# Feeding the mixer's output projection: bias as matmuls, the second read of x later, both weight halves earlier

### Which function is being tuned?

```python
h = layer_norm(gatv2(xn, src, dst, W1s, b1s, W1d, b1d, attn1) + xn, ln1_w, ln1_b)
gnn = layer_norm(gatv2(h, src, dst, Wos, bos, Wod, bod, attno), lno_w, lno_b)
...
# mixer, on the same xn: 12 heads of 64, 256 features
out = (num / den[..., None]).reshape(B, L, DIM)
mix = out @ proj_w.T + proj_b
...
x = x + gnn + mix
x = x + ffn(layernorm(x))
```

### What does the change do?

Before, x was read a second time into `x2`, the two biases (`proj_b` and the layer norm's `lno_b`) were joined and added to it on VectorE, six steps ahead of the projection; the projection's output was then added onto `x2`. After, x is read into `b1` once TensorE has transposed `b1`'s mixer output; the biases enter the projection as two matmuls with one row each, ahead of the 18 of each output tile; the evacuation writes `x2` from PSUM and `b1`. Both halves of the projection's weights are loaded at once when the mixer has used its last weights, and both are split (`weights_hi`, `weights_lo`) before the mixer output's transposes instead of one before and one after. The projection has 20 steps instead of 16, one transposed tile a step instead of up to two; the first step comes one edge tile earlier (67 instead of 68), the last three come after the last edge tile.

```diff
-PROJ_STEPS = 6 + 2 * T
-PROJ_FROM = ET - PROJ_STEPS
+PROJ_STEPS = 5 + 3 * T
+PROJ_FROM = ET - PROJ_STEPS + 3
...
             sp.wait_ge(mix_full, mix_count("v", KC - 1, 0))
             load_half(8)
+            load_half(9)
+
+            sp.wait_ge(tr_full, 3 * T)
             for a, b in PARTS:
-                sp.dma_start(x2[a:b, :, :], x.rearrange("(t p) d -> p t d", p=P)[a:b, :, :]).then_inc(xagain_loaded, 16)
-            sp.wait_ge(mix_full, len(MIX_STEPS))
-            load_half(9)
+                sp.dma_start(b1[a:b, :, :], x.rearrange("(t p) d -> p t d", p=P)[a:b, :, :]).then_inc(xagain_loaded, 16)
             load_logits(1)
...
-                if (kind, r, h) == ("num", KC - 1, 0):
-                    weights_hi([8])
-
+
+            act.wait_ge(mixo_done, T)
+            weights_hi([8, 9])
             for t in range(T):
                 transposed_hi(2, t)
-            act.wait_ge(mixo_done, T)
-            weights_hi([9])
...
-                    elif t >= PROJ_FROM - T - 1:
-                        before_project(t - PROJ_FROM + T + 1)
...
-            def before_project(i):
-
-                if i == 0:
-                    dve.wait_ge(rows_loaded["ln2"], 32)
-                    dve.wait_ge(rows_loaded["proj"], 16)
-                    dve.tensor_tensor(rows[0:P, 3, :], rows[0:P, 3, :], rows[0:P, 1, :], ALU.add).then_inc(bias_joined, 1)
-                    return
-                if i == 1:
-                    dve.wait_ge(bias_joined, 1)
-                    dve.wait_ge(xagain_loaded, 16 * len(PARTS))
-                dve.tensor_tensor(x2[:, i - 1, :], x2[:, i - 1, :], rows[0:P, 3, :], ALU.add).then_inc(x_biased, 1)
-                if i == T:
-                    weights_lo([8])
...
-                if 2 <= i < 5:
-                    for t in range(max(2 * i - 5, 0), 2 * i - 3):
-                        transposed_lo(2, t)
-                elif i == 5:
-                    weights_lo([9])
-                elif 6 <= i < PROJ_STEPS:
-                    q, t = divmod(i - 6, T)
-                    if q == 0:
-                        dve.wait_ge(x_biased, t + 1)
+                elif i < 5:
+                    weights_lo([i + 5])
+                elif i < 5 + T:
+                    transposed_lo(2, i - 5)
+                elif i < PROJ_STEPS:
+                    q, t = divmod(i - 5 - T, T)
+                    dve.wait_ge(xagain_loaded, 16 * len(PARTS))
                     u = 5 * (8 + q) + t
                     dve.wait_ge(mm_full, u + 1)
                     dve.tensor_tensor(x2[:, t, q * HALF:(q + 1) * HALF], ps[0:P, u % 4, 0:HALF],
-                                      x2[:, t, q * HALF:(q + 1) * HALF], ALU.add).then_inc(mm_used, 1)
+                                      b1[:, t, q * HALF:(q + 1) * HALF], ALU.add).then_inc(mm_used, 1)
...
                     if u >= 4:
                         pe.wait_ge(mm_used, u - 3)
+                    if q >= 8:
+                        for r in (3, 1):
+                            pe.matmul(ps[0:P, u % 4, 0:HALF], ones_row[:, :], rows[0:1, r, (q - 8) * HALF:(q - 7) * HALF],
+                                      start=r == 3, stop=False)
                     for k in range(KC):
                         last = mm3(ps[0:P, u % 4, 0:HALF],
                                    lambda s: at[:, s, k, t * P:(t + 1) * P],
-                                   lambda s: wp[q][:, s, k, :], k == 0, k == KC - 1)
+                                   lambda s: wp[q][:, s, k, :], q < 8 and k == 0, k == KC - 1)
```

More of the change, by code:

```diff
@@ L173, in build @@
         fs = sb("fs", [P, T, DX], F32)
+        (wraw8,) = zone([("wraw8", [128, KC, HALF], F32)])
         xt = sb("xt", [128, T * D], F32)
@@ L201, in build @@
             ("hot_s", [EP, G, TP], F16), ("hot_d", [EP, G, TP], F16)])
-        _, mix_w, pmt, v_row, mix_qp, mix_out = zone([
+        _, mix_w, pmt, v_row, mix_out, mix_qp = zone([
             ("under_ring", [P, 2 * G * DX], F32), ("mix_w", [128, 2, KC, 3 * 128], F32),
[L204 to L209, removed]
+            ("pmt", [128, MF], F32), ("v_row", [1, D], F32), ("mix_out", [P, T, MH, MD + 1], F32),
+            ("mix_qp", [128, 2, 2, N], F32)])
+        _, wraw9, wp8, wp9 = zone([
+            ("under_ring2", [P, 2 * G * DX], F32), ("wraw9", [128, KC, HALF], F32),
+            ("wp8", [128, 2, KC, HALF], F32R), ("wp9", [128, 2, KC, HALF], F32R)])
+        wp, wraw = [wp0, wp1] * 4 + [wp8, wp9], [wraw0, wraw1] * 4 + [wraw8, wraw9]
         _, neg = zone([
@@ L227, in build @@
         sb("zone_c", [128, 6 * 6 * INTER + 3 * PIECE + 2 * TP - T * D], F32)
-        (wraw8,) = zone([("wraw8", [128, KC, HALF], F32)])
-        wp, wraw = [wp0, wp1] * 4 + [wp8, wp9], [wraw0, wraw1] * 4 + [wraw8, wraw9]
         b1 = sb("b1", [P, T, D], F32)
@@ L252, in build @@
         z_ready, mul_ready = [sem(f"z_ready{l}") for l in range(2)], [sem(f"mul_ready{l}") for l in range(2)]
-        bias_joined, x_biased = sem("bias_joined"), sem("x_biased")
         z_moved = sem("z_moved")
@@ L1695, in _ @@
                 transposes(2, t, b1)
+            pe.wait_ge(rows_loaded["ln2"], 32)
+            pe.wait_ge(rows_loaded["proj"], 16)
             for q in (8, 9):
```

### What does the profiler show before the change?

One profiled execution on the slowest core, in us unless ns is written; L12 is line 12 of the kernel. 1 busy time (PEld: TensorE's weight loads), 2 busy tenths in 40 slices (PEclk: granted clock), 3 DMA queues, 4 the chain that ended last, 5 costly groups with the idle time before them and its releaser, 6 DMA issues.

```text
span 1347.4 us, 16250 instructions
## 1 busy us (share of the span) xinstructions
PE 1013.8 (75%) x5499; PEld 848.8 (63%) x5499; DVE 943.3 (70%) x1824; ACT 605.6 (45%) x820; POOL 578.2 (43%) x581
## 2 busy tenths in 40 slices
PE   5975555555551688898999999719397998999982
PEld 4973333333330688797778787619256997888872
DVE  6539888888884798644444454386567746999993
ACT  4106555555552898200443434501154125777770
POOL 1026777777772000013777777777300001333330
PEclk9998777877786799899999999958695999999995
DMA  9956777777775760247777767966503118999986
GB/s 325 378 185 191 210 208 208 211 211 211 209 210 150 165 169 1 82 133 253 235 233 232 236 208 203 272 221 182 155 1 128 47 60 352 403 402 404 402 325 186
DMA packets 84843, 289.48 MB, mean 215 GB/s; under 512 B 15970, under 2 KB 37768, under 8 KB 84149
## 3 DMA queue, kind: packets, MB, share of 16 engines
q0 software_dynamic: 34464, 143.72, 35.2%
q1 hardware_dynamic: 46822, 130.71, 28.6%
q10 hardware_dynamic: 3488, 14.16, 2.6%
HBM read 256.92 MB, written 31.62 MB: 214 GB/s over the span
## 4 chain that ended last, share of the span: by engine, by line
PE 48%; POOL 19%; DVE 11%; issue 9%; DMA 8%; ACT 4%; SPq 1%; DVEq 0%; POOLq 0%; ACTq 0%
PE ps L1526 9%; PE ps L1527 9%; PE ps L1528 9%; POOL dense_logits L595 7%; POOL ring_s L583 6%; POOL ring_d L589 6%; PE ps L1659 5%; PE ps L1666 3%; PE ps L1619 2%; DMA xt<-in_x_dram 2%; PE ps L1682 2%; PE ps L1689 1%; DMA ring_d<-table_dst,dst_i 1%; PE ps L1675 1%; DMA dl_b<-dense_logits 1%
## 5 line engine op out<-in xcount | busy, mean ns | idle before, releaser
L583 POOL DMA_INDIRECT ring_s<-table_src,src_i x168 | 174.3, 1038 | 317.6 <-DVE fd_stage L973 255.4
L1582 PE MATMUL ps<-hot_s,hot_d 128*125 128x512 f16 (+1 forms) x840 | 175.4, 373 | 145.0 <-ACT hot_d L714 138.3
L1582 PEld LDWEIGHTS ps<-hot_s,hot_d 128*125 128x125 f16 x840 | 112.2, 173 | 208.4 <-DVE hot_s L1054 152.5
L589 POOL DMA_INDIRECT ring_d<-table_dst,dst_i x168 | 161.1, 959 | 76.4 <-issue 50.6
L595 POOL DMA_INDIRECT dense_logits<-logits,cell_i x168 | 171.1, 1018 | 52.3 <-issue 50.6
L1101 DVE SCALAR_TENSOR_TENSOR ring_d<-ring_s,ps 128x768 f32<-128x768 f32 x84 | 80.0, 952 | 137.7 <-DMA ring_d<-table_dst,dst_i 137.4
L723 ACT COPY ps<-ring_d 128x480 f32<-128x480 f32 x84 | 47.3, 563 | 174.8 <-DMA ring_d<-table_dst,dst_i 167.4
L1526 PE MATMUL ps<-wp,at 128*125 128x384 f32 x300 | 104.8, 349 | 11.5 <-issue 4.4
L623 POOL COPY gather_i<-lst 128x1 int32 (+1 forms) x16 | 7.4, 464 | 227.4 <-DVE lst L1446 135.7
L1527 PE MATMUL ps<-wp,at 128*125 128x384 f32 x300 | 103.6, 345 | 0.0
L1528 PE MATMUL ps<-wp,at 128*125 128x384 f32 x300 | 103.3, 344 | 0.0
(11 more groups left out here) (257 smaller groups left out, 2529.0 us busy)
## 6 DMA issues: line engine op xcount, KB each, us to landing
eraw<-in_moe_w_dram SPq DMA_DIRECT2D x50, 768.0 KB, 6.7
raw<-in_moe_w_dram SPq DMA_DIRECT2D x44, 768.0 KB, 7.3
dense_logits<-neg ACTq DMA_DIRECT2D x1, 12288.0 KB, 40.7
mix_w<-in_qkv_wT_dram SPq DMA_DIRECT2D x18, 384.0 KB, 6.5
dl_a<-dense_logits SPq DMA_DIRECT2D x2, 2187.5 KB
dl_b<-dense_logits SPq DMA_DIRECT2D x2, 2187.5 KB
y_in<-y_rows SPq DMA_DIRECT2D x5, 672.0 KB
ring_s<-table_src,src_i POOLq DMA_INDIRECT x168, 4.3
```

What stands on the lines that cost most here:

```text
L583: pool.indirect_dma_start(out=ring_s[p, j, 0:WL[l]], out_offset=None, in_=table_src[l], in_offset=bass.IndirectOffsetOnAxis(ap=src_i[p, t: ...
L589: pool.indirect_dma_start(out=ring_d[p, j, 0:WL[l]], out_offset=None, in_=table_dst[l], in_offset=bass.IndirectOffsetOnAxis(ap=dst_i[p, t: ...
L1582: last = pe.matmul(ps[0:P, b, o:o + s1 - s0], hot_d[:, j, c * P:(c + 1) * P], hot_s[:, j, s0:s1], start=start and (n <= 5 or n == 9), stop ...
```

### What were the times without the change?

| | before |
|---|---|
| median of 3 runs | 1349.24 us (1348.08 to 1358.28) |
| profiled execution | 1349.24 us, span 1347.4 us |
| TensorE busy | 1013.8 us (75%) |
| VectorE busy | 943.3 us (70%) |
| ScalarE busy | 605.6 us (45%) |
| GpSimd busy | 578.2 us (43%) |
| granted TensorE clock, 848 to 878 us | 0.86 of full |
| the same, 878 to 902 us | 0.50 |
| the same, 902 to 922 us | 0.62 |
| the same, 922 to 956 us | 0.93 |
| the same, 956 to 1022 us | 0.81 |

### What was predicted before the run?

The prediction took GpSimd's indirect DMAs to bound the second edge stage; dense(1) about 1 us later and about 2 us given back summed to -1 us, so 1349 us, range 1342 to 1357 us.

### Faster or slower?

Run time went up by 0.69%.

| | before | after |
|---|---|---|
| median | 1358.29 us (19 runs) | 1366.78 us (19 runs) |
| ratio of the times, 95% interval | | 1.0069 [1.0047, 1.0091] |
| profiled execution, its span | 1349.24 us, 1347.4 us | 1363.64 us, 1361.6 us |
| TensorE busy | 1013.8 us | 1045.2 us |
| VectorE busy | 943.3 us | 937.9 us |

The changed kernel is slower by 0.69%, about 9.4 us of 1359 us. The ratio is worked out from the fast runs of both kernels and not from the two medians, which are 8.5 us apart. The two profiled executions are 14.2 us apart in span, since that of before was one of its faster ones (1349.24 us, and its median over 19 runs is 1358.29 us). The trace tells where the time went, the ratio how much it is. The last two rows of the table place it: `dense(1)` begins 15.0 us later, and the stretch behind it has not grown.

What follows compares the result with a forecast made beforehand.

Steps and rivals of the forecast that it cites:

- the slack: Second edge stage, bound by GpSimd: the projection was taken to be off the path by about 8 us.
- The price of a bias row: Projection on TensorE: each bias row was to add 0.38 us, the two 0.76 us a tile.
- Ten tiles: Projection on TensorE: 39 us with the bias rows, some 2.5 us for a slow first tile, ending near 963 us.
- The start of the projection: Ahead of the projection: steps start some 8 us earlier, but transposes end about 5 us later, near 921 us.
- The read of x: Second load of x: asked near 919 us, landing near 935 us; VectorE held about 10 us, covered by GpSimd's backlog.
- strongest way to a loss of over 1%: x takes 29 us or more, TensorE's banks stay full, projection ends near 977 us, for 1363 us; chance 0.09 for over 1% slower.
- The sum: Whole kernel: +1 us for the later dense(1), -2 us given back, so -1 us, about nothing.
- shorter pause of TensorE: Before dense(1), whose opening runs at less than full clock: a shorter pause was to give back about 2 us.
- the DMA engines' busy share: Before 878 us: less DMA traffic was listed as time given back, with no size of its own.
- Within 1%: Whole kernel's time: the case of a change within 1% was given chance 0.87.

### Why was the prediction wrong?

The main cause of the measured 0.69% is the pair of bias matmuls ahead of each of the projection's ten output tiles. Without them, and all else as changed, the kernel ran at 1.0003 [0.9976, 1.0029] of the kernel before; put alone into the kernel before, they made it 1.0067 [1.0031, 1.0103]. They raise a tile on TensorE from 3.15 to 4.84 us, and the first, which runs almost wholly at the lower clock, to 8.6 us; the first tile of the kernel before took 4.4 us and left the lower clock on its way.

**What bounds the stretch, and the slack.** The prediction took the edge stage to be bound by GpSimd and the projection to be off the path by about 8 us, the time from its last evacuation by VectorE to the landing of the logits. Both held for the kernel before. Its last projection matmul ended at 947.7 us and the logits landed at 962.7 us, so TensorE itself had 15.0 us.

**The price of a bias row: the step that failed.** It was read as 0.38 us from an entry of 12 records in 1.52 us in the chain of waits, taken as 12 matmuls of 128 float32 columns. That entry is one output tile of the mixer's `mix_v`, which the code makes with six matmuls on six chunks: a float32 matmul leaves two records. So 128 columns cost 0.25 us, 384 cost 0.76 us, and the pair of rows 1.5 us instead of 0.76. The kernel before even had a matmul of the same kind in that chain: L1664 adds a bias to `mix_v` with one float32 row of 128 columns, ahead of the six of L1666 (columns start us, us, what).

```profile
843.36 0.41 PE ps L1664 x2
843.76 1.50 PE ps L1666 x12
845.27 0.41 PE ps L1664 x2
```

That one row, with the gap ahead of it, took 0.41 us, more than the 0.38 us that the prediction gave to a row three times as wide. The new pair measured 1.48 us in four records, and 1.69 us with the gap around it (4.84 - 3.15). Ten tiles were forecast to take 39 us with 2.5 us more for the first, 41.5 us; they took 52.3 us, from 924.7 to 977.0 us, and 33.0 us before. Of the 10.8 us that the forecast had too few, 7.2 are the price of the pair (ten times 1.48 - 0.76), 2.1 the gaps around it and 1.4 the first pair at the lower clock, 2.85 us instead of 1.48. By the Trainium skill, FP8 and Floating Point Precision, section TensorE Precision Notes, true float32 takes four passes through the array. The trace agrees: 0.74 us for a bias row against 0.174 us for a matmul of the projection of the same 384 columns, 4.3 times. That a bias row contracts over one partition only did not make it cheaper.

**The start of the projection.** The last transposed tile was forecast near 921 us. TensorE ended the last transpose at 924.8 us and began the projection at once, ahead of the last split at 926.3 us, as the first tile needs only the first transposed one. VectorE took the first step 6.1 us earlier than before (888.1 instead of 894.1 us), where 8 us had been forecast. Between 897 and 925 us the edge tiles with their projection steps came 3.6 to 5.2 us apart, the widest with the two weight splits of 2.55 us in them, against the 3.9 us between GpSimd's gathers from which the prediction started. This start, 3.7 us later than forecast, and the 10.8 us above make up the 14.5 us by which the projection ended later, at 977.0 us and not at 962.5 (921 + 41.5).

**The read of x.** It was forecast to be asked for at 919 us and to land at 935 us, holding VectorE 10 us at no cost. It was asked for at 924.8 us, landed at 944.3 us and held VectorE 12.0 us. The backlog did not cover all of it, as GpSimd stood 5.9 us, but it cost nothing measurable, because TensorE's projection ended much later: without the read and its waits the ratio was 1.0065 [1.0024, 1.0106]. The prediction's strongest way to a loss of over 1% named this read as its cause, by a projection that ends near 977 us, for 1363 us. The projection did end at 977.0 us and the profiled execution took 1363.64 us, but that is a coincidence: it did so without the read as well (975.4 us), the loss stayed under 1%, and the cause was another. In a kernel without the bias rows the same read costs 7.7 us (1.0003 against 0.9946).

**The sum.** Start 10.1 us later, 19.3 us longer, less 15.0 us of slack, is 14.4 us, and the last evacuation adds 0.6 us; the traces show `dense(1)` 15.0 us later, where +1 was forecast, and the ratio makes the loss 9.4 us. For a shorter pause of TensorE ahead of `dense(1)` 2 us were to be given back. The granted clock in the first 30 us of `dense(1)` rose from 0.79 to 0.89, and the span behind its start fell by 0.8 us, from 384.7 to 383.9 us. From 848 to 878 us the DMA engines' busy share fell from 1.00 to 0.82, as was forecast; no run shows that this gave any time back. In all five altered kernels (the changed one as it is, without the bias rows, without the read of x and without both, and the kernel before with the bias rows) the start of `dense(1)` lies 4 to 6 us later against the profiled execution of before than the ratio says (for instance +4.3 us against +0.4 us without the bias rows). That would fit a profiled execution of before whose logits landed some 5 us earlier than in a typical one, which is not shown. What makes the kernel before vary so, from 1348.08 to 1372.13 us, stays open.

**The predicted time.** It started from the 1349.24 us of three runs. The 19 runs listed for it later have a median of 1358.29 us for the kernel before, so about half of the miss of 17.8 us is no effect of the change. Within 1% was the likeliest case and came true, and no change was forecast where a clear small loss was measured.

### What carries over to other kernels?

Price a matmul from the trace by the code's count of matmuls, not by the count of records: divide an entry's time by what the source issues. Work moved from an engine with slack to another has to be laid against that engine's own slack in that stretch; here 5.7 us of VectorE additions that nothing waited for made TensorE's projection 19 us longer, in a stretch where it had 15 us of slack and started 10 us later. And where an in-order engine interleaves two streams, what one stream waits for moves the end of the other too: put alone into the kernel before, the same matmuls cost as much (1.0067) although the projection started 8 us earlier, because there the last edge tile stood behind the last evacuation.

### What did the runs show of the hardware?

- A plain float32 matmul of one row, 1 x 384 against 1 x 125, took 0.74 us, and 1.43 us at the lower clock (the pair at 924.81 us: 2.85 us).
- After a pause of only 4.58 us, in the changed kernel without its bias rows, TensorE came back at half clock; it had run dense matmuls with a granted clock of 1.00 from 931 to 940 us. The busy time by stretch in that run (stretch, its length, busy time of each engine, granted clock, DMA share, GB/s) has a granted clock of 0.50, the 1.2 GHz level, for 5 us, and 1.00, the 2.4 GHz level, from 951 to 956 us. Sixteen matmuls started between 944.68 and 949.93 us, 0.33 us apart instead of 0.174, so the pause cost about 2.5 us beyond itself:

```profile
944.60:949.60 5.00, 4.92 (x15) 4.95 (x16) 5.00 (x11) 0.00 (x0) 2.45 (x2) 0.50 0.50 161
951.00:956.00 5.00, 5.00 (x31) 5.00 (x30) 5.00 (x12) 0.00 (x0) 4.08 (x4) 1.00 0.22 71
```

- GpSimd's gather beside VectorE's weight split took 2.23 us instead of 0.97. The timeline of the changed kernel:

```profile
899.41 2.55 DVE L960 TENSOR_TENSOR wp<-wraw,wp 128x2304 fp32r<-128x2304 f32 x1
...
900.58 2.23 POOL L583 DMA_INDIRECT ring_s<-table_src,src_i  x1 [0.30 <-issue]
```

The same stands at 904.47 and 905.64 us. The split reads two tiles in SBUF, and the gather takes its indices from a tile there (`src_i`). The Trainium skill, SBUF — State Buffer, section SBUF: two separate sides, says that a VectorE operation with two SBUF inputs and a GpSimd operation that reads SBUF lock each other out of a shared port pair. The gather ends 0.85 us after the split does, which agrees; no run took the split away.
